# A two-layer graph network on one core: edges sorted in groups of 25,000 instead of 20,000, with the late weights in the sort's tables

## The edit

`GROUPS` goes from 5 to 4, so a group has 25,000 edges, COLS = 200 columns of 125, 196 tiles and JT = 244 jobs. The opening takes 25,000 edges by scatter (49 blocks, 196 scatters instead of 40 and 160), layer 0 has three sorted groups and layer 1 four: 7 sorts instead of 9, 7 x 244 = 1708 jobs instead of 1845, 588 + 784 gathers instead of 628 + 785. A sort has 50 column batches instead of 40, and its 49 windows are 200 columns wide.
The tables grow, so other tiles lose their own memory: `lw1`, `wn`, `b2bc`, `bnbc` become parts of `msk`, and are loaded when the last sort of a stage has been ranked instead of in the opening; `m9` lies in `agg`; `lagr` is written in place in `slot_all`; `turned` gets its own tile; `nodes` lies in `dec_c`.

```diff
@@ -40,7 +40,7 @@
 NBLK = 2 * NW
 SW = 128
 NWS = -(-N // SW)
-GROUPS = 5
+GROUPS = 4
 SPREAD = 1
 G1 = GROUPS - SPREAD
 SORTS = G1 + GROUPS
@@ -52,7 +52,7 @@
 JT = TILES + TAILS
 JW = -(-JT // 4) * 4
 LOADS = 8
-NLOC = 160
+NLOC = 200
 BOTH = NLOC + TILES
 TREST = TILES - P
 TURN = 512 - P
@@ -80,7 +80,7 @@
 BIAS_ATOM = FINAL_ATOM + 9
 ATOMS = FINAL_ATOM + 13
 LAG = 5
-LAST_STEP = 146
+LAST_STEP = 183
 CHB = 5
 CBODIES = NW // CHB
 LASTS = NW - CHB
@@ -174,7 +174,6 @@
         nloc_all = sb("nloc_all", [P, 2 * JT])
         off_all = sb("off_all", [1, 2 * JW], I32)
         slot_all = sb("slot_all", [1, 2 * JW], I32)
-        lagr = sb("lagr", [1, JT], I32)
         code = sb("code", [P, TILES], F16)
         trash = sb("trash", [P, 1])
         soft = sb("soft", [P, 3, 2, 2 * HEADS])
@@ -185,10 +184,6 @@
         place = sb("place", [P, COLS], I32)
         w1bT = sb("w1bT", [P, KD * D])
         w2T = sb("w2T", [P, KD * D])
-        lw1 = sb("lw1", [P, KD, D])
-        wn = sb("wn", [P, 2 * KD, D])
-        b2bc = sb("b2bc", [P, D])
-        bnbc = sb("bnbc", [P, D])
         ident = sb("ident", [P, P])
         tri = sb("tri", [P, P])
         ones = sb("ones", [P, P])
@@ -214,7 +209,7 @@
         v8 = sb("v8", [P, KD, HEADS])
         qk = sb("qk", [P, KD, HEADS])
         y9 = sb("y9", [P, KD, HEADS + 1])
-        m9 = sb("m9", [HEADS + 1, D])
+        turned = sb("turned", [P, 2, P])
         st = sb("st", [P, NBLK, 6])
         mean = sb("mean", [P, NBLK])
         var = sb("var", [P, NBLK])
@@ -243,10 +238,9 @@
         after = RING * D + BATCH * TILES
         jobtile = store[:, after:after + JT]
         pick = store[:, after + JT:after + 3 * JT].rearrange("p (a n) -> p a n", a=2)
-        turned = store[:, after + 3 * JT:after + 3 * JT + 2 * P].rearrange("p (a n) -> p a n", a=2)
         node16 = hits[:, 0:TILES]
         node16i = node16.bitcast(I16)
-        nodes = hits[:, NLOC:NLOC + 2 * TILES].bitcast(F32)
+        nodes = dec_c[:, 0:TILES].bitcast(F32)
 
         raw_at = [NW * CH - 21 * D]
 
@@ -286,6 +280,9 @@
         low = area(P)
         ident16 = area(P // 2).bitcast(F16)
         raw_src, src_rows = area(EBLK).bitcast(I32), area(EBLK)
+        m9 = area(D)[0:HEADS + 1, :]
+        lw1, wn, bnbc, b2bc = (msk[:, 4 * D * c:4 * D * c + 2 * n * D].bitcast(F32) for c, n in ((2, KD), (3, 2 * KD), (5, 1), (6, 1)))
+        lw1, wn = (t.rearrange("p (k f) -> p k f", f=D) for t in (lw1, wn))
         fold = [t[:, 2 * CH * c:2 * CH * (c + 1)].bitcast(F32) for t in (msk, cum) for c in range(FSLOTS // 2)]
         w1aT, w1cT, woT = slot2k(oh, 0), slot2k(oh, 1), slot2k(oh, 2)
         w9 = slot2k(dist, 0).rearrange("p (k n) -> p k n", k=2)
@@ -474,10 +471,6 @@
 
             for n in range(CHB):
                 x_stat(n)
-            sp.dma_start(lw1[:, :, :], a["lw1"].rearrange("(k p) f -> p k f", p=P)).then_inc(s_w3, 16)
-            sp.dma_start(wn[:, :, :], a["wn"].rearrange("(k p) f -> p k f", p=P)).then_inc(s_w3, 16)
-            sp.dma_start(b2bc[:, :], a["b2"].partition_broadcast(P)).then_inc(s_w3, 16)
-            sp.dma_start(bnbc[:, :], a["bn"].partition_broadcast(P)).then_inc(s_w3, 16)
 
             def x_norm(n):
                 if n < CHB:
@@ -507,12 +500,15 @@
                 pre_store(n)
 
             sp.wait_ge(s_z, 1)
+            sp.wait_ge(s_a1, 2 + NW)
             for r in range(COPIES):
                 for n in range(sum(FILLS[:r]), sum(FILLS[:r + 1])):
                     sp.dma_start(agg[:, n * CH:(n + 1) * CH].rearrange("p (j f) -> p j f", j=2),
                                  aggc_dram[0].rearrange("(c j p) f -> c p j f", p=P, j=2)[n]).then_inc(s_zf[r], 16)
 
-            sp.wait_ge(s_a1, 2 + NW)
+            sp.wait_ge(s_rank, G1 + 1)
+            sp.dma_start(b2bc, a["b2"].partition_broadcast(P)).then_inc(s_w3, 16)
+            sp.dma_start(lw1, a["lw1"].rearrange("(k p) f -> p k f", p=P)).then_inc(s_w3, 16)
             sp.wait_ge(s_mm, JOBS1)
             sp.wait_ge(s_ps, 16 * NW)
             def x_chunk(i, q, last, ahead=0):
@@ -567,6 +563,10 @@
             for q in range(CHB):
                 sp.wait_ge(s_xs[q], 16 + 16 * CBODIES)
             streamed(x1_load, y0_g_store)
+
+            sp.wait_ge(s_rank, SORTS)
+            sp.dma_start(wn, a["wn"].rearrange("(k p) f -> p k f", p=P)).then_inc(s_w3, 16)
+            sp.dma_start(bnbc, a["bn"].partition_broadcast(P)).then_inc(s_w3, 16)
 
 
             sp.wait_ge(s_mm, len(ORDER))
@@ -1089,6 +1089,7 @@
 
             def final_atom(sig, n):
                 w128 = pR[:, 128:128 + JT]
+                lags = slot_all[:, sig % 2 * JW:sig % 2 * JW + JT]
                 if n == 0:
                     dve.wait_ge(s_offr, sig + 1)
                     dve.scalar_tensor_tensor(out=jobtile, in0=w128, scalar=-1.0 / SW, in1=dec_a[:, 0:JT],
@@ -1099,16 +1100,16 @@
                     for k in range(2):
                         r = ts(pick[:, k, :], jobtile, iotac[:, k:k + 1], -1.0, ALU.is_equal, ALU.mult)
                     r.then_inc(s_pick, 1)
-                    ts(lagr[:, :], jobtile[0:1, :], float(sig * TILES), None, ALU.add).then_inc(s_lag, 1)
+                    ts(lags, jobtile[0:1, :], float(sig * TILES), None, ALU.add).then_inc(s_lag, 1)
                 elif n == 2:
                     dve.wait_ge(s_lag, 4 * sig + 2)
-                    ts(lagr[:, :], lagr[:, :], RING - 1, None, ALU.bitwise_and).then_inc(s_lag, 1)
+                    ts(lags, lags, RING - 1, None, ALU.bitwise_and).then_inc(s_lag, 1)
                 elif n == 3:
                     dve.wait_ge(s_scat, sig + 1)
                     dve.tensor_copy(code[:, :], pS[:, 0:TILES]).then_inc(s_code, 1)
                     dve.tensor_copy(node16, pS[:, NLOC:NLOC + TILES]).then_inc(s_code, 1)
                     dve.wait_ge(s_lag, 4 * sig + 3)
-                    ts(slot_all[:, sig % 2 * JW:sig % 2 * JW + JT], lagr[:, :], 8, None, ALU.logical_shift_left).then_inc(s_lag, 1)
+                    ts(lags, lags, 8, None, ALU.logical_shift_left).then_inc(s_lag, 1)
                 elif n == 4:
                     dve.wait_ge(s_code, 2 * sig + 1)
                     base = (SPREAD + sig) * EG if sig < G1 else 0
@@ -1118,7 +1119,7 @@
                     ts(nodes, node16i, float(KEY0), None, ALU.subtract).then_inc(s_node, 1)
                 elif n == BIAS_ATOM - FINAL_ATOM - 1:
                     dve.wait_ge(s_turn, sig + 1)
-                    dve.tensor_copy(turned[:, 0, :], pS[:, TURN:TURN + P])
+                    dve.tensor_copy(turned[:, 0, :], pS[:, 0:P])
                     dve.tensor_copy(turned[0:TREST, 1, :], pR[0:TREST, TURN:TURN + P]).then_inc(s_node, 1)
                 elif n == ATOMS - FINAL_ATOM - 1:
                     dve.wait_ge(s_nl, 2 * sig + 1)
@@ -1239,7 +1240,7 @@
             tiles(0)
 
 
-            dve.wait_ge(s_w3, 64)
+            dve.wait_ge(s_w3, 32)
             def fold_in(n):
                 dve.wait_ge(s_fc[n % FSLOTS], loads_before(n % FSLOTS) + 16 * (n // FSLOTS + 1))
                 at = agg[:, n * CH:(n + 1) * CH]
@@ -1308,6 +1309,7 @@
 
 
             dve.wait_ge(s_acc, len(ORDER))
+            dve.wait_ge(s_w3, 64)
             def ratio(n):
                 q = n % CHB
                 dve.wait_ge(s_bm, n + 1)
@@ -1449,7 +1451,7 @@
 
             def turn_nodes(sig):
                 pe.wait_ge(s_node, 2 * sig + 1)
-                pe.transpose(pS[:, TURN:TURN + P], nodes[:, 0:P], ident[:, :])
+                pe.transpose(pS[:, 0:P], nodes[:, 0:P], ident[:, :])
                 pe.transpose(pR[0:TREST, TURN:TURN + P], nodes[:, P:TILES], ident[:, :]).then_inc(s_turn, 1)
 
             def job_biases(sig):
@@ -1662,7 +1664,7 @@
                 r.then_inc(s_p2, 1)
 
 
-            pe.wait_ge(s_w3, 64)
+            pe.wait_ge(s_w3, 32)
             with pe.Fori(0, CBODIES) as i:
                 def h2_transpose(q):
                     n, b = i * CHB + q, q % 2
@@ -1708,6 +1710,7 @@
 
 
             pe.wait_ge(s_acc, len(ORDER))
+            pe.wait_ge(s_w3, 64)
 
             def sums_transpose(n):
                 if n >= CHB:
```

## What the kernel has to compute

```python
h = relu(layernorm(x))                                  # all weights 256 wide, float32
agg = zeros_like(x).at[src].add(edge_attr_256)          # 100,000 rows of 256 into 6,250
attn = softmax_over_heads(q * k) * v                    # k, v from one row u; 8 heads
x = x + relu(concat([h, agg, attn @ Wo.T + bo]) @ W1.T + b1) @ W2.T + b2
h = relu(layernorm(x))
ht = relu(h @ W1_ + b1_)
msg = sigmoid(w * ht[src] + b_param)                    # w = exp(w_param)
s = clip(segment_sum(msg, dst), 1e-6, 0.9999999)        # 100,000 rows of 256 into 6,250
c = (log(s / (1 - s)) - b_param) / w
bundle = concat([ht, c]) @ Wn + bn
out = x + relu(bundle / norm(bundle))
```

## Where the time went without the edit

| | |
|---|---|
| median of 3 runs | 3066.65 us (3065.38 to 3078.39) |
| the profiled execution | 3075.16 us, its span 3073.4 us |
| mean granted TensorE clock | 0.843 of full speed |
| busy: PE, DVE, POOL, ACT | 2114.8 us (69%), 2041.6 (66%), 1785.9 (58%), 1318.8 (43%) |
| sum jobs (DVE adds) | 1845, 418 ns each |
| gathers by POOL (two tables) | 628 and 785, 995 and 984 ns each |
| scatters by POOL | 160, 1570 ns each |

### One profiled run, no edit

How to read it: one execution, slowest core, us unless ns; L and a number is a source line. 1 busy time by engine, 2 the same in 40 slices (tenths; PEclk the granted TensorE clock), 3 DMA queues, 4 the chain that set the end, 5 groups by cost and what they waited for, 6 DMA issues and landing times.

```text
span 3073.4 us, 42907 instructions
## 1 busy us (share of the span) xinstructions
PE 2114.8 (69%) x9329; PEld 1396.3 (45%) x9329; DVE 2041.6 (66%) x6057; ACT 1318.8 (43%) x4292; POOL 1785.9 (58%) x1687
## 2 busy tenths in 40 slices
PE   1578865677767767777977377776677676675685
PEld 0356752454343344354765145434335434533474
DVE  2764535777876876876664477687687687653476
ACT  0133432436435534534235343553453463363554
POOL 1586667666666666662022567666666666666327
PEclk9678875888888888989988678898898898896798
DMA  9897768436432332231656333323223222333143
GB/s 383 225 191 143 160 111 224 110 87 144 113 90 83 87 89 83 85 90 47 219 196 218 106 90 89 88 85 90 84 85 90 86 85 86 88 89 93 54 137 119
DMA packets 181614, 370.61 MB, mean 121 GB/s; under 512 B 32281, under 2 KB 100659, under 8 KB 178818
## 3 DMA queue, kind: packets, MB, share of 16 engines
q0 software_dynamic: 93168, 219.39, 28.4%
q1 hardware_dynamic: 77010, 113.58, 11.5%
q10 hardware_dynamic: 11200, 35.00, 2.9%
HBM read 281.48 MB, written 99.46 MB: 124 GB/s over the span
## 4 chain that ended last, share of the span: by engine, by line
PE 42%; DVE 24%; issue 13%; another core or an unknown queue 8%; DMA 5%; ACT 4%; DVEq 2%; POOL 2%; SPq 0%; ACTq 0%; POOLq 0%
PE bank L1393 40%; DVE agg L1155 9%; DVE oh L1086 3%; DVE hits L1082 3%; DVE cum L1041 2%; ACT oh L788 2%; ACT dist L780 2%; DVE store L1078 2%; DMA msk<-in_dst 2%; DMA agg_copy<-agg 1%; DVE cum L1011 1%; DVEq L1155 1%; DVEq L1146 1%; POOL agg_copy L623 1%
## 5 line engine op out<-in xcount | busy, mean ns | idle before, releaser
L1393 PE MATMUL bank<-store,oh 128*128 (+2 forms) x6770 | 1585.0, 377 | 695.1 <-issue 175.1
L1393 PEld LDWEIGHTS bank<-store,oh 128*128 128x128 f32 (+1 forms) x6770 | 963.1, 172 | 1291.8 <-issue 998.1
L1155 DVE TENSOR_TENSOR agg<-bank,agg 128x256 f32 x1845 | 771.9, 418 | 440.2 <-PE bank L1393 146.3
L649 POOL DMA_INDIRECT store<-g_table,idx_all x785 | 772.3, 984 | 427.7 <-issue 190.3
L788 ACT ACTIVATE oh<-dist 128x128 f32<-128x128 f32 x1845 | 519.5, 303 | 1120.4 <-PE bank L1393 757.9
L649 POOL DMA_INDIRECT store<-in_edge_attr,idx_all x628 | 624.9, 995 | 316.8 <-issue 150.6
L780 ACT ACTIVATE dist<-iota,nloc_all 128x128 f32<-128x128 f32 x1845 | 583.8, 386 | 86.8 <-PE bank L1393 41.7
L623 POOL DMA_INDIRECT agg_copy<-agg x160 | 251.2, 1570 | 195.1 <-ACT agg L744 95.3
L1078 DVE TENSOR_TENSOR store<-iota,ttab 125x628 f16<-125x628 f16 x360 | 173.1, 481 | 267.1 <-PE bank L1393 146.2
L1086 DVE TENSOR_TENSOR oh<-hits,v 125x512 f16<-125x512 f16 x720 | 287.0, 422 | 7.1
L1393 PE MATMUL bank<-agg 128*128 128x256 f32 (+2 forms) x480 | 135.9, 442 | 92.6 <-DVE agg L1176 44.5
(11 more groups left out here) (196 smaller groups left out, 1461.7 us busy)
## 6 DMA issues: line engine op xcount, KB each, us to landing
agg_copy<-store ACTq DMA_DIRECT2D x4, 6400.0 KB
agg<-in_edge_attr SPq DMA_DIRECT2D x39, 512.0 KB
store<-in_x SPq DMA_DIRECT2D x72, 256.0 KB
agg_copy<-agg_copy POOLq DMA_DIRECT2D x16, 800.0 KB
store<-g_table,idx_all POOLq DMA_INDIRECT x785
store<-in_edge_attr,idx_all POOLq DMA_INDIRECT x628
pre_scratch<-store SPq DMA_DIRECT2D x25, 256.0 KB
agg<-agg_copy SPq DMA_DIRECT2D x25, 256.0 KB
```

The source lines that it names most:

```text
L649: gp.indirect_dma_start(out=store[:, at % RING * D:(at % RING + 1) * D], out_offset=None, in_=table_dram, in_offset=bass.IndirectOffsetOnA ...
L1155: dve.tensor_tensor(to, pt[n % TB][:, 0:D], to, ALU.add).then_inc(s_acc, 1)
L1393: return pe.matmul(o, l, r, start=start, stop=stop, skip_group_check=skip)
```

## Measured

Change in run time: -0.43%.

The changed kernel takes 3059.46 us, median of 21 runs (3052.06 to 3072.3); the kernel before, run beside it, takes 3074.18 us, median of 21 (its first three runs had given 3066.65). The ratio is 0.9957, 95% interval 0.9946 to 0.9967: faster by 0.43%, about 13 us.

A forecast was written before the change was run, and what follows sets the result against it. No engine was taken as full, DVE nearest, handoffs the rest. Groups save 176 less 47, about 129 us; the opening gives back 77; net 52, less a few, about 48: 3018 us, range 2978 to 3058.

The forecast's parts named there:

- the opening gives back some 77 us: Opening: nine added blocks of 512 edges, without node work but with sort work, 8.5 us each, 77 us on the path.
- The way to a slower kernel that the forecast named: Sorting groups 310 us through PE and gather stalls, added blocks 10.5 us each: -49, about 3115 us; slower had chance 0.10.
- a sorting group grows from 244 to 296 us: Groups that sort the next one: DVE work about 230 us plus idle time makes about 296 us, from 244.
- let the idle time grow with the jobs: Sorting group: idle time beside DVE's work rises with the number of jobs, from 58 to 67 us.
- DVE is nearest to full: Sorting group before: no engine full, DVE nearest at 185.5 of 244 us, PE 171, POOL 156, handoffs the rest.
- the gain of 176 us from two groups fewer: Sorting groups of both layers: eight at 244 are 1952 us, six at 296 are 1776, 176 us saved.
- the few us set aside for its slower blocks: Opening: a few us taken off the net 52 for slightly slower blocks, leaving about 48.
- the last group, 222 to 269 us: Last group, with no sort to carry: grows from 222 to about 269 us, costing 47.
- Weights out of the opening: Opening: about 1 MB of weights loaded later instead is worth a few us at most; the later loads are hidden.

## Afterwards

### Why the forecast had the direction and most of the terms, and was too large by a factor of over three

The forecast was 3018 us (2978 to 3058), a gain of 48 us; the measured time is 3059.46 us, a gain of about 13 us against 3074.18, outside the range. The measured 0.43% is a change within 0.5%, to which the forecast gave 0.13.

**The main cause of the small gain.** A group's time goes by its tiles of 128 edges, and the change hardly changes the number of tiles: 1413 gathers become 1372, and 36 scatters are added in the opening. The last group, with no sort beside it, costs 1.41 us a tile before and 1.42 after, although it has 19% more jobs for 25% more tiles. A sort adds 19.6 us to a group before and 17.7 after. In these terms the groups lose 9 x 221.5 - 7 x 278.6 = 43 us by tiles, and 8 x 19.6 - 6 x 17.7 = 51 us by sorts, 94 in all. Of that, 74 us are handed to the opening, which takes 5,000 more edges at 74 / 5 = 15 us per thousand, while a sorting group takes a thousand edges in 12. The 137 jobs that the change removes bring next to nothing in the groups: with the 48 border jobs of every group left out the sorting groups still took 291 us instead of 296, and the last one 286 instead of 279.

**That the opening gives back some 77 us: right.** Nine more blocks on the path were foretold at 8.5 us each. The first gather came 74.3 us later; the nine blocks took 7.8 us each, at POOL's own pace of four scatters in 7.4 us, and the first 160 scatters ended 4.4 us later. With only 40 blocks the kernel took 58 us less. The way to a slower kernel that the forecast named, 10.5 us for each added block and 310 for a sorting group, came true in neither.

**That a sorting group grows from 244 to 296 us: the size after was right, its reason wrong.** The six take 296.3 us on average. The estimate had added up DVE's work and let the idle time grow with the jobs. DVE's work did grow, to 223 us instead of the foretold 230, and the rest of the group was 73 us instead of 67: two misses that cancel. With products and adds of half the width DVE had 29 us less to do and the group lost 5; so DVE's sum isn't what a group costs. That the number agreed was luck: it lay near 25% more tiles.

**That DVE is nearest to full: right by busy time only.** POOL issues its gathers 1.25 us apart at best, and busy time shows 0.95 of it, as in these two of the kernel before:

```profile
2760.88 0.95 POOL L649 DMA_INDIRECT store<-g_table,idx_all  x1 [0.30 <-issue]
2762.13 0.95 POOL L649 DMA_INDIRECT store<-g_table,idx_all  x1 [0.30 <-issue]
```

By that step 157 gathers take 196 us of a group of 241, more than DVE's 185.5. In the last group it is 196 of 221.5 us before and 245 of 278.6 after, 88% both times: this floor goes by tiles. It isn't the whole price, as is told below.

**The step that failed first: the gain of 176 us from two groups fewer.** The eight groups before were all priced at 244 us, 1952 us together. That is one window's length, and nearly the longest; the eight took 236 to 244, 1928.6 us together. The six after were priced well, 1776 against 1777.6. So the difference was 151 us, not 176: 25 us too much, in a forecast that was 28 too high for the profiled pair (48 foretold, 19.5 found). The last group adds 10 us of error; the opening, 3 us cheaper than foretold, and the few us set aside for its slower blocks, which those 74 already hold, take about 7 off again. In a difference of two large sums an error of 1% in one of them is half of the result.

**The second step: the last group, 222 to 269 us, took 278.6.** It was raised by 21%, as the sorting group was (296 / 244), and not by the tiles (25%), 10 us short. Its pace, 1.41 us a tile, stood in the trace of the kernel before.

**Weights out of the opening: right to be small, a little under-priced.** With the group size put back the kernel took 0.9979 (0.9969 to 0.9989) of the time before, about 6 us. It is half of the measured gain. That the later loads are hidden agrees with the traces: from the last sort of the first stage to the first gather of the second it is 282 us in both kernels, and behind the last gather 186.

**What ties the group to its tiles is settled only in part.** Not the number of places by which gathers run ahead: with 12 instead of 16 the sorting groups took 299.5 us against 299.9 on the same chip, the last one 288 against 282. Not the rows: gathers of 64 rows instead of 128 left the time where it was (ratio 0.9957 both times). Not DVE's work and not the number of the jobs, as the runs with half the width and without the border jobs showed. Nor PE's clock, as two stretches of the last group before show (the busy time and count of PE, PEld, DVE, ACT and POOL, then the granted clock):

```profile
2695.00:2763.00 68.00, 54.96 (x179) 27.21 (x178) 36.90 (x87) 46.32 (x174) 43.52 (x47) 1.00 0.32 90
2784.00:2887.00 103.00, 52.41 (x140) 33.49 (x140) 29.75 (x70) 39.13 (x143) 66.36 (x71) 0.67 0.32 91
```

In the first the clock stands at 2.4 GHz throughout and 87 adds stand beside 47 gathers; in the second it is 0.67 on average and 70 adds stand beside 71. A gather takes 1.45 us in both. Clock and jobs differ together here, but the crossed cases are on record too: 73 adds of half the width beside 44 gathers at a clock of 0.58 took 1.48 us a gather (2580 to 2645 us of that run), and 21 adds beside 24 gathers at 1.00, with the extra product after each job, 1.42 (2793 to 2827 us). With one more product after each job of the last group, 53 us more of PE's work, that group took 284 us instead of 279; an idle PE is thereby made unlikely, not excluded, as the added products stand in the jobs' way. POOL's step per gather is a part: 0.083 us more for each of 1372 gathers, 114 us in all, made the kernel 43 us slower. The Trainium skill says in "Perfetto Trace Analysis", section "DMA Instruction — SWDGE (GPSIMD)", that the profiled end of such an instruction is the end of writing descriptors, not of the transfer. The trace agrees: the instruction takes 0.95 us, and the last recorded landings of four gathers whose last instruction ended at 2752.9 us came at 2754.8. The other part is told below, and its cause stays open.

### What to carry to other kernels

Before forecasting what fewer, larger groups save, find the unit by which a group's time goes, from two groups of the same kernel with different work beside them: here the last group, with half of DVE's work, took 222 of 241 us, and inside it a tile took 1.45 us with 1.9 jobs to a tile and with 1.0, so neither sort nor jobs were the price, but the tile. Larger groups then only save what each group has once, here some 20 us. Count an engine's step, not only its busy time: POOL was busy 0.95 us of every 1.25 at its fastest. Take a difference of two sums from all the rows that it covers, not from one of them times their number; and price the place that work is moved to per edge, as here 15 us per thousand in the opening against 12 in the groups.

### What the runs showed of the hardware that was not expected

In the last group of the changed kernel jobs come in bursts, with pauses in which PE has started a product, all its inputs are there, and DVE and ACT stand still; POOL goes on issuing gathers until 2752.9 us and then stands too (timeline of all engines; start, duration, idle before and its releaser):

```profile
2745.81 0.42 DVE L1156 TENSOR_TENSOR agg<-bank,agg 128x256 f32 x1 [2.43 <-PE bank L1395]
...
2746.47 0.93 PE L1395 MATMUL bank<-store,oh 128*128 x2 [2.16 <-issue]
...
2749.94 0.31 ACT L788 ACTIVATE oh<-dist 128x128 f32<-128x128 f32 x1 [3.92 <-remote]
2750.03 0.42 DVE L1156 TENSOR_TENSOR agg<-bank,agg 128x256 f32 x1 [3.80 <-remote]
...
2750.70 1.22 PE L1395 MATMUL bank<-store,oh 128*128 x2 [3.30 <-ACT oh L788]
...
2751.99 0.95 POOL L649 DMA_INDIRECT store<-g_table,idx_all  x1 [0.30 <-issue]
...
2755.66 0.42 DVE L1156 TENSOR_TENSOR agg<-bank,agg 128x256 f32 x1 [5.20 <-remote]
2755.80 0.94 POOL L649 DMA_INDIRECT store<-g_table,idx_all  x1 [2.86 <-remote]
```

DVE adds a product at 2745.8, 2750.0 and 2755.7 us and then one every 0.62 us. Four completions of PE are recorded within 0.15 us at 2755.6, of products whose instructions had started up to 12 us earlier, and the tiles that they read had landed 16 us before. Many of the pauses between adds are 2.85, 3.5, 4.2, 4.9 or 5.6 us, steps of 0.70 us, and these values come back in every run. There are 34 of over 2.2 us in the last group, 126 us together, and 17 to 24 in a sorting group, 61 to 99 us. POOL, held by the completions, issues 14 gathers in 20 us where its step would allow 16. The granted clock (third number from the end) follows the bursts some us later:

```profile
2740.00:2746.00 6.00, 4.19 (x17) 2.49 (x15) 2.32 (x6) 2.93 (x11) 4.48 (x6) 1.00 0.35 105
2747.00:2760.00 13.00, 5.25 (x12) 3.44 (x12) 3.36 (x8) 4.46 (x16) 8.01 (x9) 0.50 0.29 83
2761.00:2767.00 6.00, 3.22 (x13) 1.84 (x12) 1.62 (x4) 2.72 (x11) 4.53 (x5) 1.00 0.38 111
```

The first of the three pauses begins at 2743.4 us, before the fall to 1.2 GHz, and the burst at 2755.7 comes before the rise back to 2.4. So it was not the low clock that began these pauses; whether it lengthens them is not shown. What holds the completions back was not found.

A gather of 64 rows costs POOL 907 ns against 947 for 128 rows: the price is nearly all that of the instruction, not of the rows. A scatter with addition costs 1548 ns.

With products of half the width the granted clock fell from 0.85 to 0.62 in a sorting group, and with more products in the last group it rose from 0.75 to 0.90. The Trainium skill says in "TensorE: Matmul & The Clock Gate", Part 1, that the clock stands at 1.2 GHz when PE has little to do and at 2.4 GHz when it is busy; the rows agree in direction. The groups moved by 1 to 5 us, but both runs changed PE's work along with its clock; that the pace doesn't follow the clock is read from the stretches at 0.58 to 1.00 above, with 1.42 to 1.48 us a gather.
